# Splitting the normalisation tail of each attention head pair into four stages between the key tiles

**Trace summary.** One profiled execution on the slowest core, in us unless ns is written; L12 is line 12 of the kernel. 1 busy time (PEld: TensorE's weight loads), 2 busy tenths in 40 slices (PEclk: granted clock), 3 DMA queues, 4 the chain that ended last, 5 costly groups with the idle time before them and its releaser, 6 DMA issues.

```text
span 4138.2 us, 42340 instructions; the slowest of 8 cores (4126.1 to 4138.2 us)
## 1 busy us (share of the span) xinstructions
PE 2644.4 (64%) x10745; PEld 939.3 (23%) x10880; DVE 2170.5 (52%) x3339; ACT 2426.6 (59%) x2878; POOL 670.3 (16%) x1234
## 2 busy tenths in 40 slices
PE   0597667675731987575767624576767666666686
PEld 0242111111111431111111101222323222222232
DVE  2113434353433035343444437778777878787894
ACT  1226657484821337474748427777777777777783
POOL 1010000000000100000000042324242423232340
PEclk9999889898965999898989857787887878788898
DMA  5120010101031200101010083434353434344451
GB/s 105 46 31 3 4 42 4 43 3 43 4 83 61 31 12 3 43 4 43 3 43 3 26 147 62 52 71 73 67 77 67 75 69 73 71 72 72 66 83 49
DMA packets 202282, 199.22 MB, mean 48 GB/s; under 512 B 23488, under 2 KB 166848, under 8 KB 202048
## 3 DMA queue, kind: packets, MB, share of 16 engines
q0 software_dynamic: 169792, 95.82, 18.5%
q1 hardware_dynamic: 32256, 100.68, 7.1%
HBM read 249.13 MB, written 33.55 MB: 68 GB/s over the span
## 4 chain that ended last, share of the span: by engine, by line
PE 28%; ACT 18%; DVE 16%; DVEq 13%; issue 9%; ACTq 7%; DMA 7%; POOL 1%; SPq 0%; POOLq 0%
ACT PTb L509 12%; PE pAT L523 6%; PE pA L323 5%; DMA xstream<-x 5%; PE pA L496 5%; PE pBT L525 4%; DVEq L900 3%; PE pA L955 3%; DVEq L845 3%; DVE ft L869 3%; PE pA L357 3%; DVE fki L901 3%; ACTq L858 2%; DVEq L868 2%; ACTq L920 2%
## 5 line engine op out<-in xcount | busy, mean ns | idle before, releaser
L509 ACT ACTIVATE PTb<-pA,negB 128x1024 bf16<-128x1024 f32 x1024 | 1094.6, 1111 | 555.5 <-PE pA L499 554.2
L817 PE MATMUL pA<-xn,w1s 128*128 128x512 bf16 x2006 | 624.6, 469 | 485.2 <-ACT ft L832 442.3
L680 POOL DMA_DIRECT2D w1s<-w x1024 | 559.6, 581 | 1074.5 <-PE pA L817 1049.8
L523 PE MATMUL pAT<-PTb,vtm 128*65 128x512 bf16 x1024 | 410.6, 401 | 289.8 <-ACT PTb L509 195.6
L955 PE MATMUL pA<-w2b,gbuf 128*128 128x512 bf16 x2003 | 476.5, 396 | 96.9 <-ACT gbuf L923 93.6
L496 PE MATMUL pA<-qfm,kfm 64*128 64x512 bf16 x1024 | 405.9, 406 | 59.7 <-DVEq L595 57.3
L817 PEld LDWEIGHTS pA<-xn,w1s 128*128 128x128 bf16 x2048 | 219.7, 112 | 859.1 <-issue 720.5
L525 PE MATMUL pBT<-PTb,vtm 128*65 128x512 bf16 x1024 | 408.9, 399 | 0.0
L499 PE MATMUL pA<-qfm,kfm 64*128 64x512 bf16 x1024 | 406.1, 407 | 0.0
L388 DVE COPY uAB<-pAT 65x512 f32<-65x512 f32 x64 | 44.0, 687 | 619.5 <-PE pBT L525 603.8
L468 POOL DMA_DIRECT2D attn<-stgB x64 | 33.5, 523 | 1752.3 <-PE pBT L525 833.9
(11 more groups left out here) (83 smaller groups left out, 3296.0 us busy)
## 6 DMA issues: line engine op xcount, KB each, us to landing
w1s<-w POOLq DMA_DIRECT2D x1024, 64.0 KB, 2.6
xstream<-x SPq DMA_DIRECT2D x64, 512.0 KB, 3.8
x1rd<-x1s SPq DMA_DIRECT2D x64, 512.0 KB, 4.3
x1s<-x1t SPq DMA_DIRECT2D x32, 512.0 KB, 2.9
out<-outt SPq DMA_DIRECT2D x64, 256.0 KB, 2.3
wstr<-wqkv POOLq DMA_DIRECT2D x96, 128.0 KB, 6.1
w2b<-w POOLq DMA_DIRECT2D x32, 256.0 KB, 26.0
attn<-stgB POOLq DMA_DIRECT2D x64, 64.0 KB, 1.9
```

Of the source, the lines that this page charges most:

```text
L509: sc.activation(PT[:, kt % 2, :], pA[:, off:off + 1024], AF.Exp, bias=negB[:, 0:1], scale=SCALE).then_inc(c_s.sem, 1)
L523: t.matmul(pAT[0:65, :], lhs[:, 2 * pr, :], PT[:, kt % 2, 0:512], start=(kt == 0), stop=(kt == NKT - 1), skip_group_check=True)
L680: gp.dma_start(out=w1s[:, sl, dc, :], in_=w1[dc * 128:(dc + 1) * 128, grp * 256:(grp + 1) * 256]).then_inc(c_lw[sl].sem, 16)
L817: ins = t.matmul(pA[:, hb * 512:(hb + 1) * 512], w1s[:, sl, dc, (hm % 2) * 128:(hm % 2 + 1) * 128], xn2[:, bi % 2, dc, :], start=(dc == 0) ...
```

**Starting point.**

| what | before |
|---|---|
| time, median of 3 runs | 4247.25 us (4139.71 to 4258.3) |
| time of the profiled execution | 4139.71 us |
| its span on the slowest core | 4138.2 us |
| PE (TensorE matmul) busy | 2644.4 us, 64% |
| ACT (ScalarE) busy | 2426.6 us, 59% |
| DVE (VectorE) busy | 2170.5 us, 52% |
| exponential, L509 | 1024 of 1111 ns; 555.5 us idle before them, 554.2 us of it until PE |
| reciprocals, L400 and L401 | 64 each, 3344 and 3285 ns |
| copies of pRB, L422 and L441 | 64 each, 682 to 684 ns |

**Reference program.**

```python
x = x + attn(layernorm(x), w_qkv, b_qkv, w_proj, b_proj)
x = x + ffn(layernorm(x), w1, b1, w2, b2)

# attn, per head: q, k, v = split((x @ w_qkv + b_qkv), 3 x 16 heads x 64)
a = softmax(einsum('bhqd,bhkd->bhqk', q, k) * 64 ** -0.5)
o = einsum('bhqk,bhkd->bhqd', a, v)
out = o.reshape(b, n, c) @ w_proj + b_proj
```

**Modification.** The second part of the tail becomes four stages: a matmul that spreads the first head's reciprocals, the product of the first head, the matmul of the second head, the product of the second head with the DMA. Inside a query block they are issued behind S of key tiles 4, 6, 8 and 10 of the next pair. The copies of pRB to SBUF (L422, L441) are gone: the products read pRB. At the end of a query block the four stages are issued one right behind the other.

```diff
--- before.py
+++ after.py
@@ -405,62 +405,60 @@
                 c_v.n += 1
                 return ucp, c_v.n
 
-            def emit_tail2(pr, rval):
-                def ev(t, w=rval, rg=att_guards.get("copyB")):
+            def emit_bc(pr, rval, half):
+                def ev(t, w=rval, half=half, rg=att_guards.get("mul" + ("A" if half else "B"))):
                     t.wait_ge(c_v.sem, w)
                     if rg is not None:
                         t.wait_ge(c_v.sem, rg)
-                    t.matmul(pRB[0:64, :], onesc[64:65, :], rbsb[64:65, 0:512], start=True,
-                             stop=True, tile_position=(64, 0),
+                    t.matmul(pRB[0:64, :], onesc[64:65, :],
+                             rbsb[64:65, half * 512:(half + 1) * 512],
+                             start=True, stop=True, tile_position=(64, 0),
                              skip_group_check=True).then_inc(c_pe.sem, 1)
                 p.on("tensor", ev)
                 c_pe.n += 1
-                bcA = c_pe.n
-
-                def ev(v, w=bcA):
+                if half == 1:
+                    att_guards["bcastB"] = c_pe.n
+                return c_pe.n
+
+            def emit_mul(pr, bcv, half):
+                def ev(v, pr=pr, w=bcv, half=half, shg=att_guards.get("shuffle"),
+                       pg=proj_pe_last):
                     v.wait_ge(c_pe.sem, w)
-                    v.tensor_copy(rbsb[0:64, 0:512], pRB[0:64, :])
+                    if shg is not None:
+                        v.wait_ge(c_sh.sem, shg)
+                    if pg is not None:
+                        v.wait_ge(c_pe.sem, pg)
+                    if half == 0:
+                        v.tensor_tensor(attn[0:64, pr, :], uAB[0:64, 0, :],
+                                        pRB[0:64, :], ALU.mult)
+                    else:
+                        v.tensor_tensor(stgB[0:64, :], uAB[0:64, 1, :],
+                                        pRB[0:64, :], ALU.mult)
                     v.drain()
                     v.engine_nop().then_inc(c_v.sem, 1)
                 p.on("vector", ev)
                 c_v.n += 1
-                cpA = c_v.n
-
-                def ev(t, w=cpA):
-                    t.wait_ge(c_v.sem, w)
-                    t.matmul(pRB[0:64, :], onesc[64:65, :], rbsb[64:65, 512:1024], start=True,
-                             stop=True, tile_position=(64, 0),
-                             skip_group_check=True).then_inc(c_pe.sem, 1)
-                p.on("tensor", ev)
-                c_pe.n += 1
-                bcB = c_pe.n
-                att_guards["bcastB"] = bcB
-
-                def ev(v, w=bcB):
-                    v.wait_ge(c_pe.sem, w)
-                    v.tensor_copy(rbsb[0:64, 512:1024], pRB[0:64, :])
-                    v.drain()
-                    v.engine_nop().then_inc(c_v.sem, 1)
-                p.on("vector", ev)
-                c_v.n += 1
-                att_guards["copyB"] = c_v.n
-
-                def ev(v, pr=pr, shg=att_guards.get("shuffle"), pg=proj_pe_last):
-                    if shg is not None:
-                        v.wait_ge(c_sh.sem, shg)
-                    if pg is not None:
-                        v.wait_ge(c_pe.sem, pg)
-                    v.tensor_tensor(attn[0:64, pr, :], uAB[0:64, 0, :],
-                                    rbsb[0:64, 0:512], ALU.mult)
-                    v.tensor_tensor(stgB[0:64, :], uAB[0:64, 1, :],
-                                    rbsb[0:64, 512:1024], ALU.mult)
-                    v.drain()
-                    v.engine_nop().then_inc(c_v.sem, 1)
-                p.on("vector", ev)
-                c_v.n += 1
-                att_guards["uread"] = c_v.n
-                ev_val = c_v.n
-
+                att_guards["mul" + ("A" if half == 0 else "B")] = c_v.n
+                if half == 1:
+                    att_guards["uread"] = c_v.n
+                return c_v.n
+
+            def emit_tail2_stage(st, pr, rval):
+                if st == 0:
+                    att_guards["_bc0"] = emit_bc(pr, rval, 0)
+                elif st == 1:
+                    att_guards["_mul0"] = emit_mul(pr, att_guards["_bc0"], 0)
+                elif st == 2:
+                    att_guards["_bc1"] = emit_bc(pr, att_guards["_mul0"], 1)
+                else:
+                    ev_val = emit_mul(pr, att_guards["_bc1"], 1)
+                    emit_shuffle(pr, ev_val)
+
+            def emit_tail2(pr, rval):
+                for st in range(4):
+                    emit_tail2_stage(st, pr, rval)
+
+            def emit_shuffle(pr, ev_val):
                 def ev(g, pr=pr, w=ev_val, pg=proj_pe_last):
                     g.wait_ge(c_v.sem, w)
                     if pg is not None:
@@ -532,11 +530,13 @@
                     emit_st(0, pr == 0)
                     emit_st(1, pr == 0)
                     emit_pv(0)
+                    tmarks = {4: 0, 6: 1, 8: 2, 10: 3}
                     for kt in range(2, NKT):
                         emit_st(kt, False)
-                        if kt == 8 and pending2[0] is not None:
-                            emit_tail2(*pending2[0])
-                            pending2[0] = None
+                        if kt in tmarks and pending2[0] is not None:
+                            emit_tail2_stage(tmarks[kt], *pending2[0])
+                            if tmarks[kt] == 3:
+                                pending2[0] = None
                         emit_pv(kt - 1)
                     emit_pv(NKT - 1)
                     ucp, rval = emit_tail1(c_pe.n)
```

**Estimate beforehand.** Nearly back-to-back ScalarE exponentials, fed by in-order TensorE, bound head pairs, so longer TensorE blocks add time: 4140 + 129 (net wait) + 34 (clock) - 12 (block ends) = 4291 us; predicted 4290 us, range 4235 to 4340.

**Outcome.** The edit cost 4.6% of the run time.

The kernel after the change is slower: the ratio to the kernel before is 1.0459, with an interval of 1.04 to 1.0518. The median of its 12 executions is 4365.34 us (4308.29 to 4399.0) against 4222.2 us of 14 executions of the kernel before. Between these two profiled executions the ratio is 1.041.

A forecast was written before the change was run, and what follows sets the result against it.

The forecast's parts named there:

- the wait for the reciprocals: At key tile 4, the first matmul waits for unready reciprocals, so the exponential of tile 5 starts 3.7 us late per pair.
- 1.4 us of the undivided tail: Behind key tile 8, splitting the wait and dropping two copies returns most of 1.49 us a pair, in 56 pairs.
- The net of wait and return: Inside query blocks, 3.7 us lost minus 1.4 us returned: 2.3 us a pair, 129 us over 56 pairs.
- the price of the fallen clock: After TensorE stands over 3 us, half clock gives ScalarE 2 exponentials in 3 us, not 3: 0.6 us a pair, 34 us.
- The ends of query blocks: At the eight ends, first matmul to last product falls from 4.55 to about 3.0 us without two copies, giving back 12 us.
- The sum: Whole kernel: 4140 + 129 + 34 - 12 = 4291 us.
- The strongest way to end not slower: TensorE's queue catches up and tile 8 clock dips vanish; pairs lose about 1 us: 4184 us; chance of within 2% 0.10.

**Why the direction was right and the time too low.**

The main cause of the loss is that the first of the two matmuls that spread the reciprocals was put behind key tile 4 of the next pair, where it waits 3.14 us for a count that stands behind the reciprocals of both heads, though it reads only the first head's; TensorE works in order, so the scores of tile 5 stood behind it, and ScalarE lost 4.03 us more there in each of 56 pairs. With the stages left as they are and that matmul made to wait for the first head's reciprocals alone, the kernel took 4067 to 4077 us, below the 4142 to 4148 us of the kernel before that was measured with it; with the same four stages begun behind tile 8 it took 4064 to 4066 us.

- That the wait for the reciprocals decides, and not the two copies saved, was right. The forecast read from the rows of before that the second reciprocal ends at 839.73 us and the exponential of tile 5 would start 3.7 us late. Without the fall of the clock, when ten extra matmuls kept TensorE busy, it was 3.45 + 0.10 = 3.55 us on average, and 3.58 + 0.10 = 3.68 in a pair at full clock throughout. As the change stands it is 4.03 us. The forecast took both reciprocals as needed by the first matmul; that they are not is what the repair above uses.
- That 1.4 us of the undivided tail would come back was right at tile 9 (1.41 us) and left something out: the kernel before had run at a lower clock behind its own wait at tile 8 (granted clock 0.92 from the exponential of tile 9 to the end of the pair, 1.00 after the change), and 0.34 us of tiles 10 to 15 and 0.12 us of tile 8 came back too. The net of wait and return was forecast as 2.3 us a pair; with the clock held it measured 1.67 us (idle time of ScalarE 5.21 us a pair, against 3.54 before).
- The step of the mechanism that failed is the price of the fallen clock, forecast as 0.6 us a pair, 34 us. When TensorE was kept busy in the wait, ScalarE's idle time fell from 6.69 to 5.21 us a pair, that is by 1.48 us or 83 us over 56 pairs, and the kernel came from 171 to some 87 us above the one before. What the forecast counted, half-rate exponentials behind the wait, was nearly right: 0.61 us at tiles 6 and 7 and 0.13 at tile 8. What it put at nothing is the start of tile 5 itself, for which PV of tile 3 and two score matmuls come first: it had them at full clock, about 1.3 us from the first matmul to that exponential, and that is 1.35 us with the clock held, but 2.00 us on average as the change stands. Another 0.10 us is that the matmul starts 0.35 us behind the reciprocal's end and not 0.25.
- The ends of query blocks were forecast to give back 12 us. From the first matmul to the last product it is 8 x 1.16 = 9 us less: the products that read pRB start 0.85 us after their matmul's start, and each matmul takes 0.60 us there. All that lies outside the 56 distances, these ends among it, gave back only some 5 us of time.
- That the pair came near its forecast is luck: the net wait was put 0.63 us too high and the clock 0.88 us too low, 2.3 + 0.6 = 2.9 us against 3.14. Over 56 pairs that is 163 us forecast and 176 measured; with the rest, 151 us forecast and 171 measured.
- The larger part of the miss is another step. The sum starts from 4140 us, the shortest of three executions whose median was 4247.25 us, and has no term for longer ones. Of the 12 executions measured four took 4308 to 4311 us, 17 to 20 us above the 4291 us of the sum; eight took 4340 to 4399 us, and so the median, 4365.34 us, lies some 55 us higher still. What makes the longer ones occur was not tried.
- The strongest way to end not slower was that TensorE's queue catches up over the rest of the pair and that the dips of the clock behind tile 8 vanish. The second came (0.92 to 1.00, above), the first did not: over tiles 10 to 15 ScalarE stands for 0.15 us in all, so its exponentials are back to back there and leave nothing to catch up.

The Trainium skill, page "TensorE: Matmul & The Clock Gate", section "HAM oscillation — how this bites in real kernels", describes a kernel in which a long enough wait between two bursts of matmuls sets TensorE back to half clock, so that each burst starts slow. The trace agrees: in the 3 us from the first matmul on the granted clock is 0.55 on average over the 56 pairs, and 1.00 in all of them where extra matmuls filled the wait.

One surplus stands ahead of the wait: ScalarE loses 0.37 us more at tiles 2 and 3 than before. In the traces it goes with the clock at the border of two pairs. As the change stands, in 31 of the 56 pairs the granted clock there is 1.00 and the two tiles lose 0.17 us together; in the other 25 it is 0.54 to 0.63 and they lose 1.10 us. Here this costs nothing, since the end of the reciprocals, for which TensorE waits next, does not move: the pairs of either kind lose 6.72 and 6.66 us in all. Where the stages begin behind tile 8 there is no such wait, and it does cost: 1.70 us in the 25 pairs without the dip, 2.68 in the 31 with it. Left open is why the clock falls at that border in some pairs and not in others.

**What to carry to other kernels.**

Before a small step is moved ahead in the queue of an engine that works in order, look up in the trace when its operand is ready: the place must lie behind that time, or the step must wait only for what it reads. Here a count between two reciprocals (3.3 us each) turned 171 us of loss into some 75 us of gain. Where a wait of TensorE is priced, price the work behind it at half clock too, from the first matmul on: in this kernel that was half of the loss. And start a forecast of a median from a median, or say which executions it is for.

**What was not expected of the hardware.**

- A reciprocal of 512 sums on one partition took 3344 ns on VectorE, while a copy or product of 512 columns on 64 partitions took 680 ns: 4.9 times as long for a row that fills one lane. The Trainium skill, page "VectorE: DVE Perf Modes", section "First, the fixed hardware budget", has the reciprocal as an iterated divide with a repeat count of 8, and gives no time for it. The 4.9 times are what this trace shows.
- Useless work made a kernel faster: ten more matmuls in each of 56 pairs (2.35 us for ten, in the wait) brought it from 171 to some 87 us above the kernel before.
